# Masking other experts' hidden columns on POOL instead of by a second matmul, with the own expert pieces at later steps

**Profiler page.** The page is one execution under the profiler, slowest core; times in us unless marked ns, Lnnn a source line. Parts: engine busy times, 40 slices in busy tenths (PEclk is TensorE's granted clock), DMA queues, the critical chain, the costliest instruction groups (busy, mean ns, idle before and its releaser), DMA issues.

```text
span 528.4 us, 9868 instructions; the slowest of 8 cores (525.4 to 528.4 us)
## 1 busy us (share of the span) xinstructions
PE 475.4 (90%) x3178; PEld 154.5 (29%) x3178; DVE 451.1 (85%) x666; ACT 354.5 (67%) x739; POOL 194.6 (37%) x350
## 2 busy tenths in 40 slices
PE   6689999997999999999999999998988966988975
PEld 3122222222332233223232222221234731111434
DVE  5698999996999999899999999999968548884485
ACT  3038888776788888878887887888785121778221
POOL 5827134613553173255317335510225033111123
PEclk9899999998999999999999999999999999799999
DMA  1423311132022103211420321131000005000000
GB/s 40 100 47 114 81 41 25 31 75 52 1 59 61 38 2 88 46 25 34 116 47 3 88 48 23 34 68 35 4 12 1 1 9 113 2 2 3 0 2 20
DMA packets 25698, 21.00 MB, mean 40 GB/s; under 512 B 8296, under 2 KB 23216, under 8 KB 25648
## 3 DMA queue, kind: packets, MB, share of 16 engines
q1 hardware_dynamic: 24688, 19.59, 15.7%
q10 hardware_dynamic: 960, 0.79, 0.7%
HBM read 4.43 MB, written 0.26 MB: 9 GB/s over the span
## 4 chain that ended last, share of the span: by engine, by line
PE 61%; DVE 15%; issue 12%; ACT 5%; POOLq 3%; DMA 2%; POOL 1%; SPq 1%; DVEq 0%; ACTq 0%
PE ps_pv L1184 21%; PE ps_ring L1164 19%; DVE negmax L1383 8%; ACT prob L985 5%; PE ps_s L1168 4%; PE ps_ring L1248 4%; PE ps_ring L1099 2%; PE ps_ring L1295 2%; PE ps_pv L1105 1%; DVE stats L1402 1%; PE ps_ring L1257 1%; PE ps_ring L1237 1%; PE ps_s L1305 1%; SPq L826 1%; PE ps_ring L1206 1%
## 5 line engine op out<-in xcount | busy, mean ns | idle before, releaser
L1383 DVE TENSOR_REDUCE negmax<-ps_s 128x2 f32<-128x1024 f32 x288 | 344.6, 1212 | 29.2 <-PE ps_s L1168 23.7
L985 ACT ACTIVATE prob<-ps_ring 128x512 f32<-128x512 f32 x576 | 309.5, 603 | 66.5 <-PE ps_ring L1164 61.1
L1164 PE MATMUL ps_ring<-qkx 64*128 64x512 bf16 x576 | 190.2, 388 | 16.0 <-ACT prob L985 6.6
L1168 PE MATMUL ps_s<-qkx 64*128 64x512 bf16 x576 | 188.4, 390 | 6.8 <-DMA qkx<-parts 3.5
L1184 PE MATMUL ps_pv<-prob,vx 128*32 128x512 f32 (+1 forms) x1248 | 157.9, 582 | 3.5 <-ACT prob L985 1.2
L1164 PEld LDWEIGHTS ps_ring<-qkx 64*128 64x128 bf16 x576 | 42.4, 93 | 184.1 <-issue 82.3
L658 POOL TENSOR_TENSOR negparts<-negmax,one 128x16 bf16<-128x16 f32 (+1 forms) x40 | 10.1, 252 | 186.4 <-DVE negmax L1383 167.2
L1105 PE MATMUL ps_pv<-zeros,identb 128*128 128x512 bf16 x151 | 41.4, 399 | 12.2 <-POOL identb L855 2.6
L1168 PEld LDWEIGHTS ps_s<-qkx 64*128 64x128 bf16 x576 | 40.6, 93 | 15.1 <-DVE negmax L1383 7.3
L995 ACT ACTIVATE negT<-ps_ring 64x128 bf16<-64x128 bf16 (+1 forms) x38 | 10.3, 270 | 44.5 <-PE ps_ring L1206 44.5
L1184 PEld LDWEIGHTS ps_pv<-prob,vx 128*32 128x32 f32 x1248 | 25.5, 109 | 43.9 <-issue 28.0
(11 more groups left out here) (247 smaller groups left out, 440.7 us busy)
## 6 DMA issues: line engine op xcount, KB each, us to landing
qkx<-parts SPq DMA_DIRECT2D x204, 64.0 KB, 2.0
x_before<-in_x SPq DMA_DIRECT2D x8, 256.0 KB, 2.9
qkx<-negT SPq DMA_DIRECT2D x72, 8.0 KB
w_sb<-in_w SPq DMA_DIRECT2D x2, 512.0 KB
qkx<-zeros SPq DMA_DIRECT2D x28, 32.0 KB, 1.9
qkx<-parts ACTq DMA_DIRECT2D x12, 64.0 KB, 2.3
out<-prob SPq DMA_DIRECT2D x2, 128.0 KB, 1.7
raw<-in_wd SPq DMA_DIRECT2D x1, 176.0 KB, 2.7
```

Of the source, the lines that this page charges most:

```text
L985: sc.activation(prob[:, b % P_RING, hh, :], ps_side[bank], ACT.Exp).then_inc(copied[bank], 1)
L1164: te.matmul(ps_side[bank], kx[slot][rows, h2, P * kt:P * (kt + 1)], qx[slot][rows, h2, :], start=True, stop=True).then_inc(filled[bank], 1)
L1168: last = te.matmul(out, q, k, start=True, stop=True)
L1383: ve.tensor_reduce(negmax[:, unit % 2, u + 1 - PAIR:u + 1], ps_s[pair_place(unit, u)][:], X, ALU.max, negate=True).then_inc(max_done, 1)
```

**Starting point.**

| | before |
|---|---|
| time, median of 3 | 529.82 us |
| the profiled execution's own time | 530.12 us |
| span of its slowest core (core 1) | 528.4 us |
| spans of the eight cores | 525.4 to 528.4 us |
| granted clock of the cores, mean | 0.980 to 0.987 |
| PE busy | 475.4 us, 90% |
| DVE busy | 451.1 us, 85% |
| ACT busy | 354.5 us, 67% |
| POOL busy | 194.6 us, 37% |
| chain that ended last | PE 61%, DVE 15%, issue 12%, ACT 5% |

**Computes.**

```python
x = x + _L0_attn_ref(_layernorm(x), ...)          # x: (8, 512, 128); 16 heads of 8, softmax attention
x = x + _L0_ffn_ref(_layernorm(x), Wr, br, W1, b1, W2, b2)   # the expert layer
x = x + _L1_attn_ref(_layernorm(x), ...)
x = x + _L1_ffn_ref(_layernorm(x), ...)           # gated, fp4 in blocks of 16

def _L0_ffn_ref(inputs, Wr, br, W1, b1, W2, b2):  # 8 experts, one chosen for each token
    x = inputs.reshape(B * T, D)
    probs = jax.nn.softmax(x @ Wr + br, axis=-1)
    gate, idx = jnp.max(probs, axis=-1, keepdims=True), jnp.argmax(probs, axis=-1)
    mask = jax.nn.one_hot(idx, E)
    pos = (jnp.cumsum(mask, axis=0) * mask).astype(jnp.int32)      # over all sequences
    mask = mask * (pos < C)
    ...
    h = jax.nn.relu(jnp.einsum('ecd,edf->ecf', expert_in, W1) + b1[:, None, :])
    eo = jnp.einsum('ecf,efd->ecd', h, W2) + b2[:, None, :]
    out = jnp.einsum('ecd,nec->nd', eo, combine)
```

**Modification.** The second matmul of each piece "h", its two constant tensors and the second copy of "maskT" are gone. A new piece "number" multiplies the one-hot choices by a matrix whose row e holds e + 1, so that every partition has each token's expert number; ACT copies it out. Three steps after each "h" a new piece "hmask" makes POOL compare the number with e + 1 and multiply the hidden columns by the 0 or 1 that results. The pieces of the own expert layer stand at later steps (gate 139 to 142, xg 141 to 144, maskT 145 to 150, xgT 154 to 164), and in the preparation of unit 3 "ln", "xT" and "q" stand at other steps.

```diff
--- before.py
+++ after.py
@@ -49,7 +49,6 @@
 
 WITH = 2
 EPS = 1e-5
-BIG = -3.0e38
 
 F32, BF16 = mybir.dt.float32, mybir.dt.bfloat16
 I32, U32 = mybir.dt.int32, mybir.dt.uint32
@@ -98,10 +97,12 @@
 ROUTE_BESIDE = [(112, ("stats", 2)), (114, ("ln", 2)), (128, ("xT", 2)), (136, ("logits",)), (141, ("top",)),
                 (144, ("equal",)), (146, ("rank",)), (148, ("argmax",)), (150, ("tally",))]
 
-EXPERTS = [(137, ("expl",)), (139, ("gate",)), (141, ("xg",)), (145, ("maskT",)), (154, ("xgT",))]
+EXPERTS = [(137, ("expl",)), (142, ("gate",)), (144, ("xg",)), (150, ("maskT",)), (164, ("xgT",))]
 HSTEP = ([2 * U + at for at in (48, 52)] + [n * U + at for n in (3, 4) for at in (4, 12, 16, 48, 52)]
          + [5 * U + at for at in (4, 12, 16, 48)])
 EXPERTS += [(at, ("h", n // 2, n % 2)) for n, at in enumerate(HSTEP)]
+
+EXPERTS += [(172, ("number",))] + [(at + 3, ("hmask", n // 2, n % 2)) for n, at in enumerate(HSTEP)]
 
 YSTEP = {(t, a): tuple((LAST - 1) * U + at for at in (69, 75, 80, 85))[2 * t + a] if t < 2 else (LAST - 1) * U + 101
          for t in range(NT) for a in range(2)}
@@ -169,8 +170,8 @@
         return sorted([(-START[unit] - 32, ("load",))] + ATTENTION + PROJECT_BESIDE + PREPARE_BESIDE[1:]
                       + ROUTE_BESIDE, key=lambda s: s[0])
 
-    beside = [(-50 - 2 * int(s[1][0] == "stats"), s[1]) if unit == OWN + 3 and s[1] in (("stats", 0), ("ln", 0)) else s
-              for s in PREPARE_BESIDE]
+    late = {("stats", 0): -50, ("ln", 0): -47, ("xT", 0): -40, ("q", 0): -36, ("q", 1): -34} if unit == OWN + 3 else {}
+    beside = [(late.get(s[1], s[0]), s[1]) for s in PREPARE_BESIDE]
     return ((ATTENTION_LAST if unit == LAST else ATTENTION)
             + ([] if unit == LAST else PROJECT_BESIDE if halved("proj", unit) else PROJECT)
             + (PREPARE_LAST + GATED if unit == LAST else PREPARE if unit == OWN else beside)
@@ -186,7 +187,7 @@
     AT_STEP[_at].append((_piece, _unit))
 
 
-FILLING = ("neg", "proj", "again", "rest", "xT", "q", "k", "v", "logits", "count", "maskT", "xgT", "h", "y", "xqT",
+FILLING = ("neg", "proj", "again", "rest", "xT", "q", "k", "v", "logits", "count", "maskT", "xgT", "number", "h", "y", "xqT",
            "silu", "up", "hqT", "down", "wT")
 BANKS = RING + S_RING * PAIR
 
@@ -265,7 +266,8 @@
 
 
 SOURCE = {("h", 0, 0): ("xgT",), ("y", 0, 0): ("h", E - 1, 1), ("silu", 0): ("xqT", 0), ("silu", 2): ("xqT", 1), ("down", 0): ("hqT", 1),
-          ("down", 1): ("hqT", NT - 1), ("logits",): ("xT", 2)}
+          ("down", 1): ("hqT", NT - 1), ("logits",): ("xT", 2),
+          ("number",): ("maskT",)}
 
 
 XN_READER, _last = {}, None
@@ -391,7 +393,11 @@
         iota8 = sb("iota8", [P, NT, E], I32)
         power = sb("power", [P, NT])
         one = sb("one", [P, 1])
-        elsewhere = sb("elsewhere", [P, E, P], BF16)
+        place_int = sb("place_int", [P, P], I32)
+        place_of = sb("place_of", [P, P])
+        number = sb("number", [P, T])
+        of_expert = sb("of_expert", [P, T])
+        hmasked = sem("hmasked")
         zeros = sb("zeros", [P, T], BF16)
         wqk_in = [[sb(f"w{n}{l}_in", [P, P]) for n in "qk"] for l in range(2)]
         wqk = [[sb(f"w{n}{l}", [P, P]) for n in "qk"] for l in range(2)]
@@ -473,7 +479,6 @@
         keep = sb("keep", [P, NT, E])
         taken = sb("taken", [P, NT])
         chosenT = sb("chosenT", [P, T])
-        otherT = sb("otherT", [P, T], BF16)
 
         hidden = sb("hidden", [P, E * T])
         hT = hidden[:].rearrange("p (e t) -> p e t", e=E)
@@ -866,18 +871,16 @@
                 gp.memset(upto_here[:], 1.0)
                 gp.memset(before[:], 1.0)
                 gp.memset(onesb[:], 1.0)
-                gp.memset(elsewhere[:], 0.0)
+                gp.iota(place_int[:], pattern=[[0, P]], base=1, channel_multiplier=1)
                 pool.drain()
                 gp.affine_select(out=upto_here[:], in_=upto_here[:], compare_op=ALU.is_ge, fill=0.0, base=0,
                                  pattern=[[1, P]], channel_multiplier=-1).then_inc(consts_ready, 1)
                 gp.affine_select(out=before[:], in_=before[:], compare_op=ALU.is_gt, fill=0.0, base=0,
                                  pattern=[[1, P]], channel_multiplier=-1).then_inc(consts_ready, 1)
-                gp.affine_select(out=elsewhere[:], in_=elsewhere[:], compare_op=ALU.not_equal, fill=BIG, base=0,
-                                 pattern=[[1, E], [0, P]], channel_multiplier=-1).then_inc(consts_ready, 1)
+                gp.tensor_copy(place_of[:], place_int[:]).then_inc(consts_ready, 1)
                 gp.iota(iota8[:], pattern=[[0, NT], [1, E]], base=0, channel_multiplier=0).then_inc(iota_ready, 1)
                 gp.memset(b2_sb[:], 0.0)
                 gp.memset(chosenT[:], 0.0)
-                gp.memset(otherT[:], 0.0)
                 gp.memset(qx[1].bitcast(U32), 0)
                 gp.memset(kx[1].bitcast(U32), 0x3F803F80).then_inc(ones_rows[1], 1)
                 gp.memset(wr_wide[:], 0.0)
@@ -918,6 +921,16 @@
                             for g in range(G):
                                 last = gp.tensor_copy(wqk[1][j][:, 32 * g:32 * (g + 1)], by_group(wqk_in[1][j], g))
                         last.then_inc(placed[1], 1)
+                    if kind == "hmask":
+                        e, tokens = piece[1], tokens_of(piece)
+                        if piece[1:] == (0, 0):
+                            wait_copied(pool, ("number",), unit)
+                        wait_copied(pool, ("h", *piece[1:]), unit)
+                        gp.tensor_scalar(of_expert[:, tokens], number[:, tokens], float(e + 1), 0.0, ALU.is_equal,
+                                         ALU.add)
+                        pool.drain()
+                        gp.tensor_tensor(hT[:, e, tokens], hT[:, e, tokens], of_expert[:, tokens], ALU.mult)\
+                          .then_inc(hmasked, 1)
                     if kind == "xbc":
 
                         pool.wait_ge(centred, 3)
@@ -1056,9 +1069,10 @@
                     if kind == "maskT":
                         act.wait_ge(raw_zeroed, 1)
                         wait_filled(act, piece, unit)
-                        sc.activation(chosenT[0:E, :], ps[0:E, :], ACT.Copy)
-                        sc.activation(otherT[0:E, :], ps[0:E, :], ACT.Copy, bias=1.0, scale=-1.0)\
-                          .then_inc(ps_copied, 1)
+                        sc.activation(chosenT[0:E, :], ps[0:E, :], ACT.Copy).then_inc(ps_copied, 1)
+                    if kind == "number":
+                        wait_filled(act, piece, unit)
+                        sc.activation(number[:], ps[:], ACT.Copy).then_inc(ps_copied, 1)
                     if kind == "silu":
                         wait_filled(act, piece, unit)
                         if piece[1] == 0:
@@ -1292,13 +1306,17 @@
                         turn(ps, ps_filled, lambda t: xg[:, t, :])
                     if kind == "h":
                         e, tokens = piece[1], tokens_of(piece)
-                        te.matmul(ps[:, tokens], w1_sb[:, e, :], xgT[:, tokens], start=True, stop=False)
-
-                        te.matmul(ps[:, tokens], elsewhere[:, e, :], otherT[:, tokens], start=False, stop=True)\
+                        te.matmul(ps[:, tokens], w1_sb[:, e, :], xgT[:, tokens], start=True, stop=True)\
                           .then_inc(ps_filled, 1)
+                    if kind == "number":
+
+                        te.matmul(ps[:], place_of[:], chosenT[:], start=True, stop=True).then_inc(ps_filled, 1)
                     if kind == "y":
                         t, a = piece[1:]
                         tokens = slice(P * t, P * (t + 1))
+                        if t == a == 0:
+
+                            pe.wait_ge(hmasked, 2 * E)
                         if a == 0:
                             te.matmul(ps[:, 0:D], chosenT[:, tokens], b2_sb[:], start=True, stop=False)
                         for e in range(4 * a, 4 * a + 4):
```

**Outcome.** Change in run time: +1.0%.

The changed kernel takes 535.12 us (median of 5 runs, 534.98 to 535.39) against 529.82 us: a ratio of 1.0101, 95% interval 1.0090 to 1.0112. It is slower by 1%, where 525.0 us was forecast.

The account below looks back on a forecast made before the run. PE was taken to set the pace in the eight attention units, DVE close behind. Idle time -2.0, clock -1.3, second matmul -2.4 and "number" +0.9 made -4.8 us: 525.0 us, likely between 522.3 and 528.4.

Parts of the forecast that it names:

- The second matmul of each "h": Attention units: removing sixteen matmuls of 0.21 us on PE, 3.4 us in all, was to give back 2.4 us.
- The steps moved apart: Own expert pieces: spreading them was to save 2.0 us of idle PE time and 1.3 us of clock.
- The clock term: Own expert pieces: with a smaller PE gap the granted clock should not fall to 0.67, saving 1.3 us.
- The idle time: Own expert pieces: an earlier split of the maxima was to take back 2.0 of 3.4 us of idle PE time.
- The "number" matmul: Added 512-column matmul on PE: up to 1.1 us, less where PE would wait; taken as 0.9 us of cost.
- The masks on POOL: Attention units: some 1.2 us for each "h"; POOL, 37% busy, has room, also ahead of step 15's splits.
- the way of ending slower that the prediction named: Units 3 to 5: masks at steps 7 and 15 delay the split; about 532 us; chance of slower overall 0.06.

**Why the prediction was wrong.**

**The main cause.** The forecast was 4.8 us faster; the kernel is 5.3 us slower. The main cause lies in the first 21 us, ahead of all that the forecast priced. The change took a fill of 0.95 us and a select of 1.63 us out of POOL's list of constants, so POOL's next fills, seven in more than 5 us without a gap, came earlier, onto an instruction of DVE that splits k of the first sequence (128x512, f32 to bf16). That instruction took 5.64 us in place of 0.49 and ended 0.28 us behind the last of the seven; k's DMA and PE's first scores came some 5 us later (24.45 in place of 19.60 us on core 1). Two runs show it. With a single wait added, that makes POOL pause until DVE's split is done, the changed kernel took 530.61 us in place of 535.12. With the fill and the select only moved to the end of the list, and nothing else changed, the kernel before took 536.42 us in place of 530.18.

**The step that failed.** The prediction read the diff by its pieces in the attention units and gave the constants no term: it took work removed from an engine with room as free. POOL's constants were ahead of their readers, and still are, but they were also neighbours of a DVE instruction that has to be clear of them. The Trainium skill, "SBUF — State Buffer", section "Who interferes with whom", has DVE's one-input operations of the two-port modes and POOL's instructions share one pair of memory ports, held by one at a time. By that rule the DVE instruction waits, and the trace agrees that it does: 5.64 us beside the fills, 0.49 us where it came between selects.

**The second matmul of each "h": the term was 2.4 us, it is zero.** An "h" is the product that fills one expert's hidden columns for 256 tokens; the change took out a second matmul behind each of the 16. The prediction took PE, busy without a gap, for the limit, and gave back most of 16 times 0.21 us. With that matmul left out and all else as before the kernel took 530.19 us, against 530.18 with it. The turned scores behind an "h" need a bank that ACT's exponential has to free; they only waited longer for it (the second of them came 0.40 in place of 0.29 us behind the first), and four steps with an "h" take 2.88 us either way. "PE busy" hid this, as the ends of its matmuls are modelled and the matmul filled what would else have been a wait.

**The steps moved apart: right in direction, too large.** The prediction had 2.0 us of idle time and 1.3 us of clock, 3.3 together. With the moved steps alone the kernel took 528.07 us against 530.18, a gain of 2.1 us. The clock term held: with the moved steps no core fell below full clock in that stretch, where core 1 had been at 0.67 for 4 us, and core 1, which had lost it, gained 1.3 us more than core 5, which had not. The idle time gave 1.1 us, not 2.0: PE's wait of 1.93 us for the late split of the maxima was gone, but PE now waited 1.25 us for a normalisation on POOL and 1.15 us for the maxima of DVE, which was full (3.93 and 4.00 us of two windows of 4 us).

**The "number" matmul: about right.** It was forecast as 0.9 us. No run took it out alone. The changed kernel with POOL's pause and without masks took 529.14 us, the kernel before with the moved steps alone 528.07, which leaves 1.1 us for "number" and whatever else differs between the two; by core 1's timelines, from the first split of the maxima to the last of unit 2, the difference is 0.8.

**The masks on POOL: taken as free, they cost 1.5 us.** One was estimated at 1.2 us, from half of a 128x512 operation; it takes 1.97 us, as the comparison alone takes 1.07. Two of them ahead of the split of the maxima at step 15 are 4 us, more than the 2.67 us that POOL had to spare there, and the split came late. Taking the masks out of the changed kernel with POOL's pause brought it from 530.61 to 529.14 us; leaving all of them in, but one step later and so behind that split, brought it to 529.22. This was the way of ending slower that the prediction named, and at the right step, but it is smaller than it said. There it was 1 us of waiting and 1.3 us of clock in each of three units. Measured it is 1.0 us in one of them and 0.2 to 0.3 us in the two others (core 1), and the clock did not fall. Against a gain of 4.8 us it would not have turned the sign.

**The sum.** Start +4.5 (535.12 to 530.61), masks +1.5, "number" +1.1, second matmul 0, moved steps -2.1: +5.0 of the +5.3 measured. These terms are differences from one run to the next, so they are bound to add up to the way from 530.18 to 535.12; the 0.3 us left over is the kernel before itself, 529.82 us beside the changed kernel and 530.18 us beside the experiments. Without the collision the change would still have been no gain: 530.61 us, ratio 1.0007 (0.9997 to 1.0017). Without the collision and with the masks behind the split it is a small one: 529.22 us, ratio 0.9985 (0.9975 to 0.9994).

**What to carry to other kernels.**

Work taken out of an engine that has room still moves all that stands behind it: list what then runs beside what, also in the set-up part, and look at POOL's long fills beside DVE's conversions first. A matmul that PE runs while the next one waits for a bank was free here; its price is read from the distance between two repeats of the loop, with it and without it, and not from PE's busy share. In a static order, put optional work behind the small operation that others wait for, not just ahead of it.

**What the runs showed of the hardware.**

- DVE's 128x512 f32 to bf16 instruction, which took 0.49 us between selects, ended 0.28 us behind the end of an instruction of POOL wherever the two met; what differs is which one. In the changed kernel it started at 15.61 us, beside an iota of 0.17 us, and sat through seven fills, up to 21.25 us. It got in where POOL was idle for 0.12 us, behind the fill of 'raw' (20.97), and the small fill that came next took 0.20 us in place of 0.10. The section of the Trainium skill named above has the ports held for one whole instruction; here the wait went over seven. With a pause of POOL after the second fill it ended 0.28 us behind that fill.
- Between the two 128x128 selects of the kernel before, which came one right behind the other, it did get in (0.49 us), and the second select took 0.47 us in place of 0.29. Why a select lets it in and a fill does not was not tried.
- A DVE TENSOR_TENSOR with both inputs in SBUF took 1.47 us beside a 128x1024 select of POOL that had started 0.17 us earlier, and 0.69 us beside fills and without POOL. In the kernel before it started 0.01 us ahead of that select and took 0.69 us, and the select took 1.63 us in place of 1.10. The same section of the Trainium skill has two-input operations contend only with POOL instructions that read SBUF, and the trace agrees.
- A comparison on POOL of 128x256 f32 takes 1.07 us, while its conversion of 128x512 to bf16 takes 0.62 us: halving the time of another operation with twice the columns does not give the price of one.
- Four cores of the kernel before fell in granted clock behind the stretch where PE was busy for 2.35 to 2.48 and 2.07 to 2.13 us of two windows of 4 us, core 1 to 0.67 and core 3 to 0.57. Core 5, busy for 2.46 and 2.07 us, stayed at 1.00. In the changed kernel, with the same 3.4 us of idle time in waits of at most 1.25 us, core 1 stayed at 1.00.
